# A new step table for the token work, and one more wait ahead of the value products

### What is the reference?

```python
x = x + 0.5 * ffn(layernorm(x))          # jobs "A": also q, k, v of the next line
x = x + attention(layernorm(x))          # 16 heads of 8, rotary, ALiBi, softmax
x = x + 0.5 * ffn(layernorm(x))          # jobs "C"

def ffn(x):
    scores = sigmoid(x @ gate.T)         # 8 experts; best group of 4, then the best 2, normalised to sum 1
    latent = x @ fc1.T
    routed = sum over the 2 chosen e of score[e] * (relu2(latent @ w1[e].T) @ w2[e].T)
    return routed @ fc2.T + relu2(x @ up.T) @ down.T
```

### Which lines change?

All rows of the table but a few entries get new steps. Shown are the rows of the head and the tail; those between (A 3 to C 5) change in the same manner, mostly by one to four steps. The second normalised tokens are also waited for by the value products now, which the table may put ahead of the query and key products (A 0: step 133, against 147).

```diff
--- before.py
+++ after.py
...
 PLAN = (
-    ("A", 0, dict(front=(0, 0, 0), norm=(-9, -9, -9, 0), route=(6, 11, 18, 24, 31), coef=38, hidden=(4, 7, 10, 16, 20,
-        26, 33, 48), spread=(41, 47, 55, 61), outs=(13, 13, 22, 22, 29, 29, 43, 44, 51, 51, 56, 56, 62, 63, 68, 68),
-        residual=76, norm2=(78, 91, 120), qk=(128, 131, 146, 151), value=(136, 136), norms=(165, 178),
-        own=dict(rectify=(8, 12, 15, 21, 27, 35, 44, 50), square=(9, 17, 23, 25, 30, 40, 46, 53), scale=(49, 52, 58,
-        65), exp_logits=5, take_coef=38, moments2=85, power2=88, take_xt2=124, take_low2=127, take_v=142,
-        product=(141, 145, 157, 160), sums=(154, 166), high=(159, 172), low=(170, 177), square_qk=(158, 171),
-        largest=(170, 191), statistics=-9, moments=-9, power=-9, take_xt=-9, take_low=-9, first=196, minus=204,
-        cast=205, bias=206))),
-    ("A", 1, dict(front=(0, 0, 0), norm=(1, 28, 32, 39), route=(45, 54, 60, 67, 75), coef=87, hidden=(59, 66, 71, 77,
-        81, 89, 96, 104), spread=(95, 103, 110, 123), outs=(73, 73, 83, 83, 91, 91, 99, 99, 106, 106, 112, 112, 117,
-        117, 126, 126), residual=130, norm2=(132, 149, 155), qk=(167, 173, 180, 182), value=(184, 187), norms=(192,
-        202), own=dict(rectify=(57, 69, 74, 82, 86, 89, 101, 107), square=(64, 70, 75, 84, 92, 98, 102, 109),
-        scale=(97, 105, 113, 123), exp_logits=42, take_coef=90, moments2=139, power2=143, take_xt2=156, take_low2=164,
-        take_v=187, product=(174, 179, 184, 188), sums=(181, 193), high=(185, 206), low=(189, 203), square_qk=(186,
-        189), largest=(199, 206), statistics=1, moments=14, power=19, take_xt=34, take_low=37, bound=209, minus=211,
-        fill=219))),
-    ("A", 2, dict(front=(0, 0, 0), norm=(101, 118, 125, 215), route=(215, 216, 217, 218, 219), coef=220, hidden=(213,
-        214, 215, 216, 217, 218, 220, 221), spread=(222, 223, 224, 225), outs=(216, 216, 217, 217, 218, 218, 219, 219,
-        225, 226, 226, 227, 228, 228, 229, 229), residual=230, norm2=(231, 233, 234), qk=(236, 237, 238, 239),
-        value=(240, 240), norms=(242, 243), own=dict(xload=76, moments=106, power=111, take_xt=166, take_low=198))),
+    ("A", 0, dict(front=(0, 0, 0), norm=(-9, -9, -9, 0), route=(17, 21, 22, 26, 33), coef=37, hidden=(4, 4, 4, 10, 13,
+        19, 36, 48), spread=(46, 52, 52, 58), outs=(8, 17, 17, 17, 17, 36, 50, 54, 69, 69, 69, 70, 70, 72, 72, 72),
+        residual=75, norm2=(89, 94, 104), qk=(147, 156, 159, 162), value=(133, 156), norms=(170, 175),
+        own=dict(rectify=(9, 10, 10, 30, 30, 38, 49, 49), square=(10, 21, 27, 33, 33, 46, 51, 56), scale=(44, 46, 59,
+        74), exp_logits=0, take_coef=36, moments2=94, power2=89, take_xt2=115, take_low2=131, take_v=154,
+        product=(139, 141, 166, 166), sums=(145, 168), high=(156, 162), low=(151, 169), square_qk=(159, 168),
+        largest=(186, 195), statistics=-9, moments=-9, power=-9, take_xt=-9, take_low=-9, first=196, minus=201,
+        cast=208, bias=210))),
+    ("A", 1, dict(front=(0, 0, 0), norm=(16, 24, 32, 39), route=(44, 49, 60, 74, 82), coef=89, hidden=(54, 68, 72, 75,
+        85, 89, 90, 90), spread=(94, 96, 121, 123), outs=(73, 73, 83, 92, 96, 96, 104, 104, 122, 122, 122, 122, 122,
+        125, 126, 126), residual=136, norm2=(136, 148, 159), qk=(169, 173, 173, 173), value=(180, 194), norms=(188,
+        202), own=dict(rectify=(54, 66, 66, 80, 80, 80, 92, 107), square=(62, 80, 80, 84, 92, 104, 104, 109),
+        scale=(97, 113, 118, 126), exp_logits=43, take_coef=91, moments2=139, power2=135, take_xt2=160, take_low2=168,
+        take_v=189, product=(175, 179, 190, 190), sums=(182, 193), high=(175, 204), low=(195, 209), square_qk=(173,
+        195), largest=(199, 207), statistics=8, moments=18, power=18, take_xt=35, take_low=36, bound=209, minus=211,
+        fill=214))),
+    ("A", 2, dict(front=(0, 0, 0), norm=(103, 119, 124, 215), route=(211, 214, 216, 218, 218), coef=220, hidden=(211,
+        214, 214, 215, 216, 218, 220, 221), spread=(222, 223, 224, 225), outs=(215, 217, 217, 217, 217, 217, 219, 219,
+        224, 224, 226, 227, 229, 229, 229, 231), residual=228, norm2=(231, 233, 234), qk=(235, 236, 237, 239),
+        value=(240, 240), norms=(238, 243), own=dict(xload=73, moments=106, power=113, take_xt=166, take_low=199))),
...
-    ("C", 6, dict(front=(417, 421, 422), norm=(424, 426, 427, 429), route=(430, 431, 432, 433, 434), coef=435,
-        hidden=(429, 430, 431, 432, 433, 434, 435, 436), spread=(437, 438, 439, 440), outs=(431, 431, 432, 432, 433,
-        433, 434, 434, 440, 440, 441, 441, 442, 442, 443, 445), residual=447)),
-    ("C", 7, dict(front=(438, 435, 440), last=(437, 437, 436, 438, 438, 439, 441), norm=(444, 445, 446, 448),
-        route=(448, 449, 450, 451, 452), coef=453, hidden=(448, 448, 448, 449, 449, 452, 453, 454), spread=(454, 454,
-        455, 455), outs=(449, 449, 450, 450, 451, 451, 452, 452, 456, 457, 456, 457, 456, 457, 456, 457),
-        residual=457, own=dict(rectify=(448, 449, 449, 450, 450, 451, 452, 453), square=(449, 450, 450, 451, 451, 452,
-        453, 454)))),
+    ("C", 6, dict(front=(417, 423, 424), norm=(425, 426, 428, 429), route=(431, 431, 431, 432, 433), coef=435,
+        hidden=(429, 430, 431, 432, 433, 434, 435, 436), spread=(437, 438, 439, 440), outs=(431, 432, 439, 439, 440,
+        443, 443, 444, 444, 444, 445, 445, 445, 445, 446, 446), residual=453)),
+    ("C", 7, dict(front=(434, 435, 437), last=(437, 437, 441, 438, 438, 443, 442), norm=(443, 445, 446, 446),
+        route=(454, 454, 454, 454, 454), coef=460, hidden=(448, 449, 454, 455, 455, 458, 460, 464), spread=(464, 464,
+        465, 465), outs=(459, 459, 459, 459, 464, 464, 464, 465, 465, 466, 466, 466, 466, 467, 467, 467),
+        residual=468, own=dict(rectify=(450, 452, 453, 453, 454, 460, 461, 461), square=(453, 455, 455, 455, 461, 461,
+        461, 464)))),
...
             def value(job, side):
                 if side == 0:
+                    pe.wait_ge(xt2_ready, job.chunk + 1)
                     if not job.head:
                         bank_h_read("value", job, 0)
                     elif job.twin:
```

More of the change, by code:

```diff
@@ L586 @@
-    ("A", 2, dict(front=(0, 0, 0), norm=(101, 118, 125, 215), route=(215, 216, 217, 218, 219), coef=220, hidden=(213,
-        214, 215, 216, 217, 218, 220, 221), spread=(222, 223, 224, 225), outs=(216, 216, 217, 217, 218, 218, 219, 219,
-        225, 226, 226, 227, 228, 228, 229, 229), residual=230, norm2=(231, 233, 234), qk=(236, 237, 238, 239),
-        value=(240, 240), norms=(242, 243), own=dict(xload=76, moments=106, power=111, take_xt=166, take_low=198))),
-    ("A", 3, dict(front=(0, 0, 0), norm=(219, 223, 224, 228), route=(228, 230, 230, 233, 234), coef=235, hidden=(225,
-        226, 227, 229, 230, 232, 233, 235), spread=(237, 238, 239, 240), outs=(238, 239, 240, 241, 241, 242, 241, 242,
-        242, 243, 243, 244, 245, 245, 248, 249), residual=250, norm2=(252, 253, 254), qk=(256, 257, 258, 259),
-        value=(260, 260), norms=(261, 263))),
@@ L594 @@
[L594 to L600, removed]
-        value=(294, 294), norms=(297, 297))),
@@ L602 @@
[L602 to L608, removed]
@@ L609 @@
-    ("A", 7, dict(front=(0, 0, 0), norm=(308, 311, 313, 317), route=(318, 319, 320, 321, 322), coef=323, hidden=(315,
-        316, 318, 319, 320, 321, 322, 323), spread=(325, 326, 327, 328), outs=(326, 327, 328, 329, 329, 331, 332, 332,
-        333, 333, 334, 335, 335, 336, 336, 337), residual=339, norm2=(339, 341, 342), qk=(345, 345, 346, 347),
-        value=(348, 348), norms=(349, 351))),
-    ("C", 1, dict(front=(280, 284, 286), norm=(320, 323, 325, 331), route=(331, 333, 334, 334, 336), coef=337,
-        hidden=(332, 334, 335, 336, 337, 338, 339, 340), spread=(339, 340, 341, 342), outs=(344, 344, 345, 345, 346,
-        346, 347, 348, 349, 350, 350, 351, 351, 352, 352, 353), residual=354)),
@@ L616 @@
[L616 to L627, removed]
@@ new lines @@
+    ("A", 2, dict(front=(0, 0, 0), norm=(103, 119, 124, 215), route=(211, 214, 216, 218, 218), coef=220, hidden=(211,
+        214, 214, 215, 216, 218, 220, 221), spread=(222, 223, 224, 225), outs=(215, 217, 217, 217, 217, 217, 219, 219,
+        224, 224, 226, 227, 229, 229, 229, 231), residual=228, norm2=(231, 233, 234), qk=(235, 236, 237, 239),
+        value=(240, 240), norms=(238, 243), own=dict(xload=73, moments=106, power=113, take_xt=166, take_low=199))),
+    ("A", 3, dict(front=(0, 0, 0), norm=(221, 223, 223, 228), route=(227, 227, 227, 227, 227), coef=232, hidden=(225,
+        226, 227, 228, 230, 232, 233, 234), spread=(237, 238, 239, 244), outs=(238, 238, 240, 241, 241, 241, 242, 242,
+        242, 243, 243, 244, 245, 245, 245, 247), residual=249, norm2=(251, 254, 254), qk=(256, 257, 258, 259),
+        value=(260, 260), norms=(261, 263))),
@@ new lines @@
+    ("A", 4, dict(front=(0, 0, 0), norm=(235, 242, 244, 246), route=(246, 246, 248, 249, 249), coef=252, hidden=(247,
```

(33 more changed lines are left out.)

### What does the profiler show before the change?

One profiled execution on the slowest core, in us unless ns is written; L12 is line 12 of the kernel. 1 busy time (PEld: TensorE's weight loads), 2 busy tenths in 40 slices (PEclk: granted clock), 3 DMA queues, 4 the chain that ended last, 5 costly groups with the idle time before them and its releaser, 6 DMA issues.

```text
span 747.3 us, 18920 instructions
## 1 busy us (share of the span) xinstructions
PE 678.4 (91%) x7798; PEld 365.2 (49%) x7798; DVE 436.0 (58%) x1167; ACT 534.5 (72%) x461; POOL 200.2 (27%) x174
## 2 busy tenths in 40 slices
PE   5996999999999989899999999998989899878977
PEld 3884634454454545355535545454445344423556
DVE  4679354667667567648478663673565353424544
ACT  3686487878679677687786695867877787767614
POOL 1116223232432512322425243131132211201130
PEclk9999599999999999999999999999999999988979
DMA  8013512132046140305112301324222000020100
GB/s 263 1 29 112 150 33 68 49 90 61 28 124 155 50 118 6 95 27 142 35 32 51 92 19 44 104 54 108 49 49 62 5 20 6 11 63 6 38 16 19
DMA packets 41024, 46.38 MB, mean 62 GB/s; under 512 B 9186, under 2 KB 27210, under 8 KB 40802
## 3 DMA queue, kind: packets, MB, share of 16 engines
q1 hardware_dynamic: 39122, 43.70, 21.3%
q10 hardware_dynamic: 1808, 1.39, 0.6%
HBM read 25.48 MB, written 19.32 MB: 60 GB/s over the span
## 4 chain that ended last, share of the span: by engine, by line
PE 46%; ACT 15%; DVE 3%; issue 2%; POOL 0%; POOLq 0%; DVEq 0%; ACTq 0%
ACT weights L1415 15%; PE f_acc L1054 13%; PE f_scores L1032 10%; PE f_bank_h L1004 9%; PE f_bank_o L1181 7%; PE f_bank_c L1158 1%; PE f_bank_h L1082 1%; PE f_bank_h L1217 1%; DVE weights L1810 1%; PE f_bank_c L1123 1%; PE f_bank_c L1125 1%; PE f_acc L1181 0%; PE f_bank_c L1134 0%; PE f_bank_h L1113 0%; PE f_scores L1004 0%
## 5 line engine op out<-in xcount | busy, mean ns | idle before, releaser
L1415 ACT ACTIVATE weights<-f_scores 128x2048 f32<-128x2048 f32 (+3 forms) x213 | 394.2, 1851 | 95.8 <-PE f_scores L1032 92.5
L1054 PE MATMUL f_acc<-weights,v_res 128*9 128x512 f32 (+7 forms) x1888 | 230.5, 567 | 2.9 <-DVE f_o_out L1796 2.0
L1032 PE MATMUL f_scores<-q_op,k_full 25*128 25x512 f32 (+8 forms) x1328 | 115.9, 395 | 32.9 <-ACT weights L1415 27.7
L1181 PEld LDWEIGHTS f_bank_o<-w_out,f_hid 128*32 128x32 f32 (+1 forms) x3424 | 109.5, 114 | 73.6 <-issue 70.2
L1810 DVE TENSOR_TENSOR weights<-weights,ediag 128x512 f32<-128x512 f32 x128 | 93.4, 735 | 72.3 <-ACT weights L1415 67.2
L1181 PE MATMUL f_bank_o<-w_out,f_hid 128*32 128x128 f32 (+1 forms) x3424 | 129.0, 276 | 0.0
L1453 POOL TENSOR_TENSOR f_hid<-f_hid,f_relu 128x512 f32<-128x512 f32 x52 | 73.9, 1423 | 161.2 <-DVE f_hid L1669 161.1
L1032 PEld LDWEIGHTS f_scores<-q_op,k_full 25*128 25x128 f32 (+1 forms) x1328 | 56.0, 186 | 108.9 <-ACT weights L1415 74.2
L1453 POOL TENSOR_TENSOR f_hid<-f_relu 128x512 f32<-128x512 f32 x52 | 57.1, 1099 | 166.0 <-ACT f_relu L1328 163.8
L1328 ACT ACTIVATE f_relu<-f_bank_h 128x512 f32<-128x512 f32 x106 | 63.3, 597 | 42.8 <-PE f_bank_h L1004 42.7
L1004 PE MATMUL f_bank_h<-xn_t,w_hi 128*128 128x512 f32 x224 | 85.5, 464 | 3.0 <-DVE xn_t L1569 1.4
(11 more groups left out here) (243 smaller groups left out, 729.0 us busy)
## 6 DMA issues: line engine op xcount, KB each, us to landing
q_parts<-f_parts SPq DMA_DIRECT2D x24, 256.0 KB, 3.0
k_parts<-f_parts SPq DMA_DIRECT2D x24, 256.0 KB, 3.5
q_op<-q_parts SPq DMA_DIRECT2D x48, 96.0 KB
k_full<-k_parts SPq DMA_DIRECT2D x48, 96.0 KB
o_scratch<-f_o_out SPq DMA_DIRECT2D x124, 18.0 KB
x_ln<-in_L_attn_x_dram SPq DMA_DIRECT2D x8, 256.0 KB, 3.9
rope<-const_rope SPq DMA_DIRECT2D x1, 2048.0 KB, 9.2
x_scratch<-f_res SPq DMA_DIRECT2D x8, 256.0 KB, 2.4
```

The costliest lines, as they stand in the source:

```text
L1032: last = nc.tensor.matmul(scores[:, j, at + lo:at + hi], k_full[rows, g, kt * P:(kt + 1) * P], q_op[rows, g, CHUNK * half + lo:CHUNK * hal ...
L1054: last = nc.tensor.matmul(acc[BLOCK * j:BLOCK * j + VW, 0:piece.width], v_res[:, c // HALVES, piece.kt, col:col + VW], weights[:, n % WEIG ...
L1181: last = nc.tensor.matmul(made[strip, t * P:(t + 1) * P], hid[:, m, t * P + strip.start:t * P + strip.stop], w_out[:, m, :], start=(m == 0 ...
L1415: nc.scalar.activation(weights[:, n % WEIGHTS, :, 0:width], scores[:, :, 0:width], ACT.Exp).then_inc(exps_done, 1)
```

### How long did it take before?

| | before |
|---|---|
| median of 3 runs (lowest to highest) | 744.61 us (744.25 to 746.72) |
| profiled execution: time, span | 749.13 us, 747.3 us |
| busy: TensorE, ScalarE, VectorE, GpSimd | 678.4, 534.5, 436.0, 200.2 us |
| mean granted TensorE clock | 0.971 |
| head, 0 to 80 us: TensorE busy | 71.8 us of 80 |
| 80 to 600 us: TensorE busy | 491.4 us of 520 |
| 600 to 700 us: TensorE, ScalarE busy | 87.8, 75.5 us of 100 |
| 700 to 748 us: TensorE busy | 37.1 us of 48 |

### Faster or slower?

New time over old: 0.9747, so faster.

The changed kernel took 726.19 us (723.71 to 728.60, four runs) beside 744.55 us for the kernel before: 0.9747 of its time, 95% interval 0.9705 to 0.9789, a gain of 18.4 us in the medians.

A forecast was written before the change was run, and what follows sets the result against it. The prediction took TensorE to set the pace at the end of attention, running without a gap. It summed 744.6 - 2 (end of attention) - 2 (behind the turn) - 0.5 (head) = 740.1 us, range 735 to 746.

The forecast's parts named there:

- the many small shifts of the middle at zero: Rows between head and tail (A 3 to C 5): their many small step shifts were put at zero gain.
- The turn of the last job's tokens: End of attention: six output products leave steps 431 to 434 for TensorE's 2.82 us token wait; 2 us net gain.
- Behind the turn: Tail after the last job's tokens: earlier gate of C 7, products moved into TensorE's waits for VectorE; about 2 us gain.
- The head: Before attention: A 1's value products partly fill the 3.05 us gap before its last norm product; minus 0.5 us.
- Head and tail together: The forecast's whole gain, from end of attention, tail and head: 2, 2 and 0.5 us.
- The prediction's rival: Head: extra A 2 products and later A 1 key store cost 6 us, giving 746.5 to 747 us; slower 0.14.

### Why was the prediction wrong?

It forecast 740.1 us (735 to 746); the kernel took 726.2 us. The direction was right; the size was not, and the reason was not the one it gave.

**The step that failed: "the many small shifts of the middle at zero".** The prediction put down the new steps of the rows A 3 to C 5 as worth nothing, without a reason. This is where the gain came from. With the new rows of the middle alone, the head's and the tail's left old, the kernel took 729.55 us, 17.7 us less than before by the ratio of the runs (14.1 to 21.2; 15.9 by the medians), which can't be told from all of the 18.4 us. The main cause is that TensorE's token work is shared more evenly among the steps of attention. A step takes at least 2.49 us (exponential 1.88 us, then scores 0.61 us), and beside the exponential TensorE has room for 0.9 us of token work. A hidden product fits there, two output products fit there, but both take 3.22 us together. From step 223 to 395 there were 21 steps with a hidden product and two or more outputs, and now there are 5. With the new middle alone, but 35 outputs pushed back into full steps, 9.2 us of the 17.7 us were lost again (738.61 us), and TensorE's waits for exponentials rose from 10.1 to 16.0 us in steps 223 to 395.

The prediction did read this mechanism correctly in one place. It took six outputs out of steps 431 to 434, which held a hidden product and two outputs each, for 2.6 us; those steps went from 12.84 to 10.55 us, 2.3 us less, as none can fall below 2.49 us. It didn't ask how many other steps had this form. Adding up each step's products, from the old and the new table, against the room in a step gives 8.6 us for steps 223 to 395, of the 13.8 us measured there between the two traces.

**The rest of the 17.7 us** is less sure. TensorE's other waits, for VectorE, ScalarE's rectified tokens and a DMA, fell from 8.0 to 4.1 us in the same steps; that this is worth as much in the kernel's time is argued, not shown. Neither part of the new rows does the work alone: the new output steps alone took 743.63 us, everything else of the middle alone 743.95 us, and both 729.55. By the adding up, the outputs' new places are the gaps that the other products' new places leave: 0.3 and 1.0 us for the two halves, 6.8 us for both. What remains, 4 to 5 us, wasn't isolated. The clock may have a part in it: its mean was 0.975 in 25 runs of the kernel before and 0.979 in four with the new middle alone, an estimate of 3 us at most (0.0035 of 745 us).

**The turn of the last job's tokens, 2 us net for six outputs postponed from steps 431 to 434 into a wait ahead of this turn: came, in two pieces.** Steps 431 to 434 gave 2.3 us, and from the end of the last exponential to this turn it took 15.3 us with the new tail (two traces) and 15.9 to 17.4 us with the old one (six traces), 0.5 to 2.1 us less. The six postponed outputs were done in time that TensorE had spent waiting, as forecast. How much of the second piece is the clock's stays open: the whole tail took 39.0 and 39.1 us with the new rows and 40.0 us in the one trace of the old rows with the same clock in it, 0.96; the longer ones, up to 42.4 us, had 0.86 to 0.93.

**Behind the turn, 2 us for an earlier gate of the last job and products moved into waits for VectorE: mis-sized.** From the turn to the end it took 23.7 and 23.8 us with the new tail and 24.1 to 25.3 us with the old one, 0.3 to 1.6 us less. The gate did come earlier, by 4.3 us between the traces before and after. But the 0.69 and 0.70 us that the prediction read as waits of TensorE are the lengths of two VectorE instructions: TensorE worked through the first but for 0.1 us and waited 0.61 us for the second, so there was half as much idle time to fill. And only the four outputs moved there; one hidden product stood behind the turn of the coefficients in the old table already (step 454 against 453).

**The head, 0.5 us from a shorter wait ahead of its last norm product: did not come.** The gap did shrink, from 3.05 to 1.28 us, but attention's first exponential started at 81.81 us instead of 81.54. TensorE's granted clock was lower: between 60 and 80 us it was 0.59 on average, against 0.83.

**Head and tail together, 4.5 us: not found alone.** With only their rows new, the kernel was 3.8 us slower than before (748.99 us), though its tail was 1.0 to 3.4 us shorter in the traces: the head ran 5.3 us longer, and two steps early in attention lost another 5.3 us. At the first of them VectorE came late, having stood for 12.95 us at the residual of job A 2, whose last output the new row puts three steps later, with the routing of the old row of A 3 behind it; the second holds a query or key product of the new A 2 beside a hidden product and the coefficients of the old A 3. On top of the new middle they bring 729.55 to 726.19 us, and the intervals of the two (0.9716 to 0.9811 and 0.9705 to 0.9789) don't tell these apart. The prediction's rival, that the new head delays attention or prolongs the lower clock by 6 us, is not shown: the trace with the new head and tail alone has such a delay, but in the trace of the whole change, with the same head, attention starts at 81.81 us.

### What carries over to other kernels?

Where a loop's step has a shortest time set by a chain between two engines, work on the side is free up to the room in that step, and costs in full beyond it; so count the work of each step against the room, over all steps, before putting a reordering down at zero. Two halves of a schedule that gain nothing each can gain much together, where each was placed into the other's gaps (here 0.2% and 0.4% alone, 2.4% together). Evening the load out by hand on the old rows gave 3.7 us (1.1 to 6.2) where adding up the steps gave 6.4: waits for other engines rose by 2.3 us as those for exponentials fell by 5.1.

### What was not expected of the hardware?

TensorE's clock fell to half near the end of the head in all eight traces, and where it came back differed. With the head's and the tail's rows alone, busy time by stretches of 5 us (the third number from the right is the granted clock):

```profile
75.00:80.00 5.00, 3.83 (x8) 2.16 (x8) 1.31 (x8) 0.98 (x2) 2.20 (x3) 0.50 0.95 295
...
90.00:95.00 5.00, 5.00 (x92) 4.15 (x90) 3.00 (x9) 1.90 (x1) 0.00 (x0) 0.50 0.28 78
```

and with the whole change, which has the same head:

```profile
55.00:60.00 5.00, 1.38 (x8) 0.88 (x7) 4.08 (x10) 2.62 (x7) 3.21 (x4) 1.00 0.12 24
60.00:65.00 5.00, 4.53 (x10) 2.76 (x10) 1.81 (x4) 2.38 (x4) 2.17 (x2) 0.50 0.69 225
...
80.00:85.00 5.00, 3.82 (x37) 2.92 (x39) 3.14 (x14) 3.35 (x5) 1.04 (x1) 0.84 0.37 107
```

After 5 us with TensorE busy for 1.38 us, the clock was 0.50 (1.2 of 2.4 GHz) in the next five. With the same rows for the head it was 0.50 from 75 to 95 us in one kernel, and at 0.84 from 80 to 85 us in the other, and their first exponentials stand 5 us apart (86.79 and 81.81 us). Single executions of one kernel differ by such amounts too: the kernel before took 741.61 to 749.77 us in 25 runs. So a difference of some microseconds in the head is read only from several runs, and the parts under a clock of 1.00 are the ones to compare between two traces.
